# A two-layer decoder on one core: batch 0 alone at the head, and the front of the last feed-forward inside the third attention stream

## What was changed

At the head, rows of batch 0 are loaded first and normed alone, on VectorE with a root by integer guess and Newton steps; the first six bias loads get a semaphore of their own, and the other twelve, the mask and the small weights are loaded from inside the stream. The rest of X is normed in slots -22 to -13. Queries are stacked ahead of keys, and for batch 0 ScalarE issues two of the three query parts. At the seam ahead of the third stream the loads of the feed-forward's weights are gone from SyncE (they are issued during the stream), and the row of ones for the shifts is written inside the stream.

In the third stream, norm roots of batches 0 to 3, 4 to 5 and 6 to 7 are taken apart from each other. GpSimd normalises the rows of six batches, TensorE transposes them and computes their router logits, VectorE does the routing of twelve tiles in slots 116 to 127, and batch 0's experts begin in slot 128, in the drain. Square roots are taken on VectorE with Newton steps. The last two batches' front stands behind the stream, and their routing among batch 1's experts.

```diff
-        GROUPS = ((0, B // 2), (B // 2, B))
+        GROUPS = ((0, 1), (1, B), (0, B // 2), (B // 2, B), (0, 4), (4, 6), (6, 8))
+        ROOTS = {0: (2, 3), 2: (4, 5, 6)}
+        LAST = B * 2 + B - 1
...
+        FRONT = (79, 95, 111)
+        ROUTED = ((0, TJ * 6), (TJ * 6, NT))
+        ROUTE_PARTS = 8
+        EXPS = 2
+
+        def normalise_rows(pool, b):
+
+            pool.wait_ge(s_gr, NROOT * (5 if b < 4 else 6 if b < 6 else 7))
+            wait_past(pool, f_xT, b - 1)
+            for j in range(TJ):
+                nc.gpsimd.tensor_scalar(xf[b % 2][:, j, :], X[:, b * TJ + j, :], mv[:, b * TJ + j, 0:1],
+                                        rstd[:, b * TJ + j:b * TJ + j + 1], ALU.subtract, ALU.mult).then_inc(f_xn, 1)
+
+        def add_expert_bias(pool, b):
+            pool.wait_ge(f_xn, TJ * (b + 1))
+            nc.gpsimd.tensor_tensor(X[:, b * TJ:(b + 1) * TJ, :], X[:, b * TJ:(b + 1) * TJ, :],
+                                    f_sb2[:].unsqueeze(1).broadcast_to([P, TJ, D]), ALU.add).then_inc(f_xb, 1)
+
+        def row_transposes(pe, b, to):
+            pe.wait_ge(f_xn, TJ * (b + 1))
+            for m in range(DH):
+                for j in range(TJ):
+                    last = nc.tensor.transpose(to[:, m * S + j * P:m * S + (j + 1) * P], xf[b % 2][:, j, m * P:(m + 1) * P], ident[:])
+            last.then_inc(f_xT, 1)
+
+        def keep_rows_transposed(act, b, frm):
+            act.wait_ge(f_xT, b + 1)
+            nc.scalar.copy(xT_all[:, :, b * S:(b + 1) * S], frm[:].rearrange("p (k s) -> p k s", k=DH)).then_inc(s_fk, 1)
+
+        def router_logits(pe, p):
+
+            pe.wait_ge(s_fk, 2 * p + 2)
+            for i in range(2):
+                for j in range(TJ):
+                    lo = (2 * p + i) * S + j * P
+                    for k in range(DH):
+                        last = nc.tensor.matmul(bank[7][:, (TJ * i + j) * E:(TJ * i + j + 1) * E], xT_all[:, k, lo:lo + P], f_router[:, k, :],
+                                                start=k == 0, stop=k == DH - 1)
+            last.then_inc(s_lg, 1)
+
+        def copy_logits(dve, p):
+            dve.wait_ge(s_lg, B + p + 1)
+            nc.vector.tensor_copy(logits[:, 2 * TJ * p:2 * TJ * (p + 1), :],
+                                  bank[7][:, 0:2 * TJ * E].rearrange("p (j e) -> p j e", e=E)).then_inc(s_lgc, 1)
+
+        def centred_logits(dve, u):
+
+            lo, hi = ROUTED[u]
+            dve.wait_ge(s_lgc, B + 3 + u)
+            step(dve, nc.vector.tensor_tensor(logits[:, lo:hi], logits[:, lo:hi], f_ebias[:].unsqueeze(1).broadcast_to([P, hi - lo, E]), ALU.add))
+            nc.vector.scalar_tensor_tensor(expv[:, lo:hi], logits[:, lo:hi], -1.0, logits[:, lo:hi], ALU.mult, ALU.max).then_inc(f_rt, 1)
+
+        def exp_of_logits(act, u):
+            lo, hi = ROUTED[u]
+            act.wait_ge(f_rt, 2 * u + 1)
+            nc.scalar.activation(expv[:, lo:hi], expv[:, lo:hi], ACT.Exp, scale=-1.0).then_inc(s_re, 1)
+
+        def one_more(dve, u):
+            lo, hi = ROUTED[u]
+            dve.wait_ge(s_re, EXPS + 2 * u + 1)
+            nc.vector.tensor_scalar(score[:, lo:hi], expv[:, lo:hi], 1.0, None, ALU.add).then_inc(f_rt, 1)
+
+        def log_of_sum(act, u):
+            lo, hi = ROUTED[u]
+            act.wait_ge(f_rt, 2 * u + 2)
+            nc.scalar.activation(cf[:, lo:hi], score[:, lo:hi], ACT.Ln).then_inc(s_re, 1)
+
+        def expert_weights(dve, u, part):
+
+            lo, hi = ROUTED[u]
+            sc, ex, rk, lg, c_, sq, h_ = (x[:, lo:hi] for x in (score, expv, rank, logits, cf, f_root, f_half))
+            shape = [P, hi - lo, E, E]
+            b_, t_ = f_beats[:, 0:hi - lo], f_ties[:, 0:hi - lo]
+            I32 = mybir.dt.int32
+            if part == 0:
+                dve.wait_ge(s_re, EXPS + 2 * u + 2)
+                step(dve, nc.vector.tensor_scalar(sc, sc, -1.0, None, ALU.add))
+                step(dve, nc.vector.tensor_scalar(rk, sc, 0.0, None, ALU.is_equal))
+                step(dve, nc.vector.tensor_scalar(sc, sc, 1e-30, None, ALU.max))
+                step(dve, nc.vector.reciprocal(sc, sc))
+            if part == 1:
+                step(dve, nc.vector.tensor_tensor(sc, sc, ex, ALU.mult))
+                step(dve, nc.vector.tensor_tensor(sc, sc, c_, ALU.mult))
+                step(dve, nc.vector.tensor_tensor(rk, rk, ex, ALU.mult))
+                step(dve, nc.vector.tensor_tensor(sc, sc, rk, ALU.add))
+                step(dve, nc.vector.scalar_tensor_tensor(sc, lg, 0.0, sc, ALU.max, ALU.add))
+            if part == 2:
+                step(dve, nc.vector.tensor_scalar(sq.bitcast(I32), sc.bitcast(I32), 1, None, ALU.logical_shift_right))
+                step(dve, nc.vector.tensor_scalar(sq.bitcast(I32), sq.bitcast(I32), -1.0, float(0x5F3759DF), ALU.mult, ALU.add))
+                step(dve, nc.vector.tensor_scalar(h_, sc, -0.5, None, ALU.mult))
+            if part in (2, 3, 4):
+                step(dve, nc.vector.tensor_tensor(ex, sq, sq, ALU.mult))
+                step(dve, nc.vector.tensor_tensor(ex, ex, h_, ALU.mult))
+                step(dve, nc.vector.scalar_tensor_tensor(sq, ex, 1.5, sq, ALU.add, ALU.mult))
+            if part == 4:
+                step(dve, nc.vector.tensor_tensor(ex, sc, sq, ALU.mult))
+            if part == 5:
+                step(dve, nc.vector.tensor_tensor(b_, ex.unsqueeze(2).broadcast_to(shape), ex.unsqueeze(3).broadcast_to(shape), ALU.is_gt))
+                step(dve, nc.vector.tensor_tensor(t_, ex.unsqueeze(2).broadcast_to(shape), ex.unsqueeze(3).broadcast_to(shape), ALU.is_equal))
+            if part == 6:
+                step(dve, nc.vector.tensor_tensor(t_, t_, lower[:].unsqueeze(1).broadcast_to(shape), ALU.mult))
+                step(dve, nc.vector.tensor_tensor(b_, b_, t_, ALU.add))
+            if part == 7:
+                step(dve, nc.vector.reduce_sum(rk, b_, AX.X))
+                nc.vector.scalar_tensor_tensor(c_, rk, float(TOPK), ex, ALU.is_lt, ALU.mult).then_inc(f_cf, 1)
+                dve.wait_ge(f_cf, u + 1)
+
...
         def attention_dve(dve, first):
-            norm_dve(dve, NORM[first])
+            if first:
+                norm_dve(dve, NORM[first])
             base = B * first
 
...
+            if not first:
+                dve.wait_ge(s_x, 16)
+                first_stats(0, TJ)
+                moments(0, 0)
+                for part in range(3):
+                    group_root(0, part)
             for s in slots(first):
                 ahead = s + AHEAD
                 if 0 <= ahead < H * STREAM[first]:
                     row_max(base + ahead // H, ahead % H)
+                if s == -24 and not first:
+                    permute_weights()
+                    dve.wait_ge(s_const, 1)
+                    nc.vector.tensor_copy(identb[:], ident[:]).then_inc(s_idb, 1)
+                if s == -23 and not first:
+                    dve.wait_ge(s_b0, 16 * 6)
+                    output_bias_scaled(dve, 0, oT[:, 0])
+                if s == -22 and not first:
+                    dve.wait_ge(s_xrest, 16)
+                    first_stats(TJ, NT)
+                if s == -15 and not first:
+                    moments(0, 1)
+                    group_root(1, 0)
+                if s == -14 and not first:
+                    output_bias_added(dve, 0, bank[5])
+                    group_root(1, 1)
+                if s == -13 and not first:
+                    group_root(1, 2)
+                if s == 8 and not first:
+                    dve.wait_ge(s_b, 16 * 13)
+                    nc.vector.tensor_scalar(kmask[:], kmask8[:], MASKED, None, ALU.mult).then_inc(s_idb, 1)
+                if s == 24 and not first:
+                    chunk_constants()
...
-                for u in range(len(GROUPS)):
-                    done_at = GROUPS[u][1] - 1
+                for u in ROOTS[first]:
+                    done_at = B * first + GROUPS[u][1] - 1
                     if due(first, s, 24) == done_at:
-                        moments(1, u)
+                        moments((1, None, 5)[first], u)
                     for part in range(3):
                         if due(first, s, 25 + part) == done_at:
                             group_root(u, part)
+                if first:
+                    for p in range(3):
+                        if s == FRONT[p] + 4:
+                            copy_logits(dve, p)
+                    if s == 116:
+                        centred_logits(dve, 0)
+                    if s == 118:
+                        one_more(dve, 0)
+                    for part in range(ROUTE_PARTS):
+                        if s == 120 + part:
+                            expert_weights(dve, 0, part)
+                    for e, at_ in enumerate((133, 135, 137, 138, 140, 141, 142)):
+                        if s == at_:
+                            if e == 0:
+                                dve.wait_ge(f_xb, 1)
+                            accumulate(dve, 0, e)
+
```

(213 more changed lines are left out.)

291 lines of the change are left out of this document (119 added, 172 removed).

## What the kernel has to compute

```
x = x + windowed_attention(layernorm(x))        # 16 heads of 16, |i-j| <= 64
x = x + cross_attention(layernorm(x), ctx, mask)
x = x + top2_experts_with_capacity(layernorm(x))  # 8 experts, 1024 wide, gelu
x = x + memory_attention(layernorm(x))          # 8 heads of 128, chunks of 64
x = x + cross_attention(layernorm(x), ctx)      # "third attention stream"
x = x + ffn(layernorm(x))                       # below

def ffn(X):                                     # 8 experts, each 128 wide, dense
    shared = silu(X @ sW1 + sb1) @ sW2 + sb2
    logits = X @ routing_W.T + expert_bias
    a = sqrt(softplus(logits))
    combine = a where it is among the top 2 of its row, else 0
    y[e] = silu(X @ rW1[e] + rb1[e]) @ rW2[e] + rb2[e]
    return shared + sum_e combine[:, e] * y[e]
```

## Baseline

| | value |
|---|---|
| time, median of 3 | 1864.15 us |
| the profiled execution's own time | 1866.19 us |
| its span in the profile | 1864.5 us |
| mean granted TensorE clock | 0.933 |
| TensorE busy | 1604.8 us (86%) |
| VectorE busy | 970.5 us (52%) |
| ScalarE busy | 695.0 us (37%) |
| GpSimd busy | 561.5 us (30%) |

### One profiled run, no edit

How to read it: one execution, slowest core, us unless ns; L and a number is a source line. 1 busy time by engine, 2 the same in 40 slices (tenths; PEclk the granted TensorE clock), 3 DMA queues, 4 the chain that set the end, 5 groups by cost and what they waited for, 6 DMA issues and landing times.

```text
span 1864.5 us, 31457 instructions
## 1 busy us (share of the span) xinstructions
PE 1604.8 (86%) x10409; PEld 1231.3 (66%) x10409; DVE 970.5 (52%) x3149; ACT 695.0 (37%) x1671; POOL 561.5 (30%) x782
## 2 busy tenths in 40 slices
PE   2798999999726999959999999999995688885999
PEld 1566666565424666648889899899884455544888
DVE  3588889888441000136544435444443488865444
ACT  2455554555311211213334334343341356553322
POOL 4466565565251110121012011120101356552000
PEclk9799999999857999979999999999996799995999
DMA  5334342223111332340000000000002222210000
GB/s 142 87 111 115 88 112 71 69 65 111 39 67 41 128 102 100 121 144 1 1 1 1 2 1 1 2 1 1 1 1 63 73 68 68 69 36 0 12 17 17
DMA packets 140167, 100.16 MB, mean 54 GB/s; under 512 B 21862, under 2 KB 133539, under 8 KB 139760
## 3 DMA queue, kind: packets, MB, share of 16 engines
q1 hardware_dynamic: 132736, 89.94, 17.0%
q0 software_dynamic: 3072, 7.45, 1.1%
q10 hardware_dynamic: 4208, 0.86, 0.3%
HBM read 42.11 MB, written 18.91 MB: 33 GB/s over the span
## 4 chain that ended last, share of the span: by engine, by line
PE 69%; DVE 10%; issue 7%; ACT 4%; POOL 3%; SPq 3%; DMA 2%; ACTq 1%; DVEq 0%; POOLq 0%
PE bank L1122 6%; PE bank L1134 6%; PE bank L1472 4%; PE bank L594 4%; PE bank L1774 3%; PE bank L1784 3%; PE bank L1535 3%; PE bank L696 3%; PE bank L1567 3%; PE bank L636 3%; PE bank L715 2%; SPq L537 2%; PE bank L1510 2%; DVE inverse L444 2%; PE bank L653 2%
## 5 line engine op out<-in xcount | busy, mean ns | idle before, releaser
L510 POOL TENSOR_TENSOR psums<-arena 128x256 f32<-128x256 f32 x384 | 283.5, 746 | 266.2 <-ACT arena L835 260.2
L835 ACT ACTIVATE arena<-bank 128x512 f32<-128x512 f32 (+1 forms) x384 | 211.7, 562 | 282.4 <-PE bank L653 254.4
L1424 POOL TENSOR_TENSOR arena<-arena,ones 128x256 f32<-128x256 f32 x64 | 46.5, 727 | 461.5 <-ACT arena L1657 461.4
L636 PE MATMUL bank<-arena 96*128 96x256 bf16 (+1 forms) x768 | 145.0, 272 | 42.8 <-DMA arena<-q_part 24.3
L653 PE MATMUL bank<-arena 98*128 98x256 bf16 (+1 forms) x768 | 141.4, 265 | 0.9 <-ACT arena L835 0.5
L636 PEld LDWEIGHTS bank<-arena 96*128 96x128 bf16 x768 | 56.2, 99 | 119.0 <-issue 28.9
L1472 PE MATMUL bank<-ctxs,arena 128*128 128x256 f32 (+1 forms) x512 | 120.6, 360 | 0.0
L1122 PE MATMUL bank<-oT,arena 128*128 128x512 f32 x256 | 113.8, 603 | 1.0 <-ACT oT L1152 1.0
L1134 PE MATMUL bank<-arena 128*128 128x256 f32 x512 | 112.6, 380 | 0.7 <-ACT arena L1159 0.7
L426 DVE CUSTOM_DVE_ANT_0 masked<-bank,kmask 128x256 bf16<-128x256 f32 x256 | 95.6, 418 | 26.9 <-PE bank L636 26.4
L1134 PEld LDWEIGHTS bank<-arena 128*128 128x128 f32 x512 | 96.6, 190 | 15.0 <-ACT arena L1159 1.5
(11 more groups left out here) (322 smaller groups left out, 3554.2 us busy)
## 6 DMA issues: line engine op xcount, KB each, us to landing
arena<-k_part SPq DMA_DIRECT2D x288, 64.0 KB, 2.4
arena<-q_part SPq DMA_DIRECT2D x288, 64.0 KB, 2.4
arena<-in_L_ffn_w SPq DMA_DIRECT2D x16, 1024.0 KB, 8.0
xe_rows<-arena SPq DMA_DIRECT2D x16, 257.0 KB, 3.6
arena<-xe_rows SPq DMA_DIRECT2D x16, 257.0 KB, 8.7
out_rows<-arena SPq DMA_DIRECT2D x16, 256.0 KB, 3.3
ctxs<-in_ctx SPq DMA_DIRECT2D x16, 256.0 KB, 3.4
X<-in_x SPq DMA_DIRECT2D x1, 2048.0 KB, 9.9
```

The costliest lines, as they stand in the source:

```text
L510: nc.gpsimd.tensor_tensor(psums[:, i % 8, :], probsT[:, i % 8, 0, :], probsT[:, i % 8, 1, :], ALU.add).then_inc(s_ps, 1)
L636: last = nc.tensor.matmul(bank[i % 2][:, j * cols:(j + 1) * cols], qS[0:STACK, g % 2, head_of(i), j * P:(j + 1) * P], kS[0:STACK, g % 2, h ...
L835: nc.scalar.activation(to, frm, ACT.Exp).then_inc(s_ex, 1)
```

## On the chip

The kernel now needs 2.5% less time.

The changed kernel takes 1816.83 us (median of 4 runs, 1815.55 to 1818.71) against 1865.7 us for the kernel before on the same chip (median of 4 runs; 1864.15 us was the median of the first three of them): a ratio of 0.9746, 95% interval 0.9732 to 0.976. That is 48.9 us less, 2.5%. The profiled execution has a span of 1816.9 us, 47.6 us under the 1864.5 us of before.

A forecast was written before the change was run, and what follows sets the result against it. The prediction took start-up chains at head and tail, not matmul rate, to bound the kernel where the change touches it: 1864 less 21 (head) less 29 (tail, 38 saved against some 9) gives 1814 us, range 1796 to 1832.

The forecast's parts named there:

- The head is worth 21 us: Head: first score near 27 us instead of 50.7, 24 us earlier, about 3 us given back, net 21 us.
- The 3 us for ScalarE's thirteen loads: Head: ScalarE issues thirteen loads, 0.65 us each, just where batch 1 needs it, giving back about 3 us.
- The gap behind the last residual shrinks by 38 us: Tail: batch 1 begins about 24 us after the last residual instead of at 62 us, 38 us saved.
- forecast 24: Tail: batch 1 of the feed-forward should begin about 24 us after the last residual.
- The third stream pays about 9 us for the inserted work: Third stream: 14 us of VectorE work, 8 us of TensorE work and two table loads cost some 9 us.
- the tail nets 6.2 us and not 29: Tail: 38 us saved behind the last residual against some 9 us in the third stream, net 29 us.
- forecast 8: Third stream: the inserted work takes about 8 us of TensorE.
- TensorE's idle time in the drain: Drain of the third stream: TensorE is busy 6.4 of 10 us, but a low clock waits there.
- The strongest adverse case: Third stream: inserted steps wait in program order at each batch, stretching it over 50 us; given little, slower overall 0.03.
- the 1875 us named: Whole kernel: the end time forecast if waits in program order stretch the third stream by over 50 us.

## Looking back

### Why the prediction was right in its total and wrong in some of its steps

The forecast was 1814 us (1796 to 1832) and the time 1816.8 us. The total stands by luck: the third stream cost 21.5 us more than was booked, and two gains that weren't booked at all, 11 and 9.7 us, made up for it.

**The main cause of the gain is the shorter head: only batch 0's rows and six bias loads stand ahead of the first scores.** With the head of the change alone the kernel took 1827.2 us against 1861.7, 34.6 us less, where the whole change gave 48.9 us. Of that some 20 to 22 us are the shorter path to the first residual, and 10 to 11 us came in the memory stage, which the change doesn't touch.

- *The head is worth 21 us: first score 24 us earlier, 3 given back.* The size was right, the way to it was not quite. The first score came 19.4 us earlier, at 31.3 us and not at 27, since VectorE's first step of the root took 4.6 us instead of 0.17 while GpSimd ran a row of eleven fills, the longest of 4096 columns, and two normalisations took 2.3 us instead of 0.7 under its next fill. The 3 us for ScalarE's thirteen loads weren't given back where the forecast had it: the lead was 22.0 us at the first residual. It was still 21.7 us at the fourteenth of that stream's sixteen residuals and 20.1 us at the last; what took the difference wasn't isolated.

- *The gap behind the last residual shrinks by 38 us.* Right: from that residual to the end it is 145.5 us instead of 182.2, 36.7 us less. Batch 1's experts start 18.4 us after the residual (forecast 24), but the batch then takes 21.9 us instead of some 16.6, since the routing of the last four tiles stands between its steps.

- *The third stream pays about 9 us for the inserted work.* This step failed: it pays 30.5 us, so that the tail nets 6.2 us and not 29. The inserted matmuls were nearly sized right (10.6 us of transposes and router logits on TensorE in the trace, forecast 8). The forecast added up the busy time of VectorE and TensorE and asked how much idle time would take it in. The stream's engines walk the slots in program order, and the inserted work sets waits between them. TensorE waited three times 2.1 us for ScalarE's copy before it could use the bank again, and its granted clock fell from 1.00, 1.00 and 0.96 to 0.90, 0.94 and 0.78 in the three stretches with a front. A second PSUM bank for the second batch's transposes alone took 5.8 us off the kernel and brought the first two back to 1.00. The third stayed low with that bank (0.78) and without any front (0.82), so its cause is another one and stays open. Leaving the fronts out took 15.0 us off the stream, leaving most of the routing out 8.2 us; the last 7 us weren't isolated. The forecast looked at TensorE's idle time in the drain. In the drain it was the routing that delayed the last heads: their reciprocals stood behind it on VectorE, and two table loads of 1.28 us lay between ScalarE's exponentials.

- *Nothing was booked for the memory stage.* It became 11 us faster, because its loop on VectorE lies 21 instructions further on and no longer stands still at its turns: 21 idle instructions added to the old kernel, with nothing else, took it from 1861.7 to 1851.9 us. No reading of the diff alone gives this; the sign was in the trace of before, a round of 76.5 us beside one of 70.5 us, with idle time that nothing had caused. That the stall is a fetch of instructions rests on this shift and on the fetch packets: one queue has three of them at each of the four stalled turns (two in the old kernel, two in the old kernel with only the seam changed) and none at the same turns of the kernels without the stall. The Trainium skill, in Runtime: NRT & Kernel Launch, section Instruction fetch mechanics, says that a taken branch whose target has left the engine's window of instructions has to wait for a fetch; the traces here agree, with 4.2 us of idle at such a turn in one place of the loop and 0.3 us in the other.

- *Nothing was booked for the seam ahead of the third stream.* It was 8.5 us shorter up to the first score and 9.7 us up to the first residual. Both causes could be read before: VectorE's 0.17 us operation that took 4.99 us beside GpSimd's fill, and a context load queued behind seven loads that nobody needed yet. In the old kernel, with nothing changed but the fill moved into the stream and the context load put ahead of the seven, the seam up to the first score went from 31.3 to 25.0 us. The kernel took 1858.4 us instead of 1861.7. The Trainium skill, in SBUF — State Buffer, section Who interferes with whom, says that a VectorE operation in a two-port mode and a GpSimd operation exclude each other for a whole instruction; the trace agrees at the seam, where the operation took 4.99 us and ended with the fill. In the head it waited 4.6 us, and not for one instruction of GpSimd but until the last of a row of fills had ended. In which mode VectorE's operations ran, the traces don't show.

The strongest adverse case, that waits in program order stretch the stream by over 50 us, named the right mechanism for the failed step; its size was 30.5 us. Its price didn't follow from the forecast's own terms either: 1864 less 21 and 38 plus 50 is 1855 us, and the 1875 us named would take a stretch of 70 us. The forecast gave it little because GpSimd and ScalarE have idle time, and idle time says nothing about a wait that stands in the order of the program.

### What to carry to other kernels

Work put into a stream whose engines run in lockstep costs what its handshakes cost, not only its busy time: count the places where the busiest engine must wait for another engine's copy, give these a buffer of their own, and look in the trace for the clock that goes with such waits. Ahead of any forecast look in the old trace for operations that take twenty times their usual time and for idle time without a cause at the turn of a loop, since a change of code may remove or bring them anywhere. When a stage moves that the change doesn't touch, shift the program by some idle instructions and measure that alone.

### What the runs showed of the hardware that was not expected

- Adding 21 instructions that do nothing to VectorE's program made the kernel 9.8 us faster (ratio 0.9948, 0.993 to 0.9965). The two stalls that it removed cost some 5.7 us each in the length of a loop's round, for 4.2 us of idle VectorE and a short stretch at a granted clock of 0.50 behind it.
- VectorE's constant-add on 128x16 numbers took 4.99 us beside GpSimd's fill of 2x8192 elements (6.92 us), and 0.17 us without it. A fill on two partitions took as long as one on 128: 3.51 us for 128x4096 float32 and the same for 2x4096.
- TensorE's granted clock in the third stream fell to 0.90 and 0.94 in two stretches in which TensorE was busy 28.7 of 33 and 27.7 of 31 us but waited 2 us at a time; with the second bank, and also with the fronts left out, it stayed at 1.00 in both.
